# Local attention stage: the batch loop written out, key copies ahead of exponents in two tiles, half a chunk of the gate matmul set later

### Which function is being tuned?

```python
def _layer(x, wqkv, qs, ksc, wo, lg, lb, w1, b1, w2, b2):
    h = shift_token(x)                        # second half of the columns one token later
    q, k, v = jnp.split(h @ wqkv, 3, axis=-1) # 8 heads of 64
    q = l2norm(q) * qs
    k = l2norm(k) * ksc
    q, k = rotary_xpos(q, k)
    o = local_attention(q, k, v)              # windows of 128: own and previous, softmax
    x = x + o @ wo
    h = shift_token(x)
    h = (h - mu) / jnp.sqrt(var + 1e-05) * lg + lb
    h = h @ w1 + b1
    a, g = jnp.split(h, 2, axis=-1)
    h = a * jax.nn.gelu(g, approximate=False)
    x = x + h @ w2 + b2
    return x
...
x = x + _L1_ffn_ref(_layernorm(x, axis=-1), ...)   # the two layers
```

### What does the change do?

All five engines' `Fori` loops over the batches become Python loops, so that the four iterations are written out with constants in place of the register. In tiles 0 and 1 ScalarE copies the next tile's turned queries and keys ahead of the first half of the exponents of the odd half tile, not between its halves. The value half of chunk 0 leaves tile 6; its two matmuls are made in tile 7, one ahead of and one behind the heads' outputs (`times_v`) of the even half tile.

```diff
-                with sp.Fori(0, BATCH) as b:
+                for b in range(BATCH):
...
-                with gp.Fori(0, BATCH) as b:
+                for b in range(BATCH):
...
                     for m, done in ((0, g_done), (1, a_done)):
-                        for k in range(DC):
-                            ins = pe.matmul(a[:, m * 512:m * 512 + GW], w1[:, k, 1 - m, ch * P:(ch + 1) * P], HN[:, k, q * GW:(q + 1) * GW],
-                                            start=(k == 0), stop=(k == DC - 1))
+                        if m == 0 or j:
+                            for k in range(DC):
+                                gate_part(q, ch, m, k, a, done)
+
+                def gate_part(q, ch, m, k, a, done):
+                    ins = pe.matmul(a[:, m * 512:m * 512 + GW], w1[:, k, 1 - m, ch * P:(ch + 1) * P], HN[:, k, q * GW:(q + 1) * GW],
+                                    start=(k == 0), stop=(k == DC - 1))
+                    if k == DC - 1:
                         ins.then_inc(done.sem, 1)
...
-                with pe.Fori(0, BATCH) as b:
+                for b in range(BATCH):
...
+                            if n + 1 == N:
+                                gate_part(0, 0, 1, 0, QK, a_done)
                             times_v(2 * n)
+                            if n + 1 == N:
+                                gate_part(0, 0, 1, 1, QK, a_done)
                             turn_e(2 * n + 1)
...
-                with a.Fori(0, BATCH) as b:
+                for b in range(BATCH):
...
                             keep_e(2 * n)
                             if n + 2 == N:
                                 keep_x(n - 3)
+                            if n < 2:
+                                keep_q(n + 1)
+                                keep_k(n + 1)
                             exp(2 * n + 1, 0, UH // 2)
-                            if n + 1 < N:
+                            if not (n < 2) and n + 1 < N:
                                 keep_q(n + 1)
                                 keep_k(n + 1)
                             exp(2 * n + 1, UH // 2, UH)
...
-                with v.Fori(0, BATCH) as b:
+                for b in range(BATCH):
```

### What did one profiled run look like?

One profiled execution on the slowest core, in us unless ns is written; L12 is line 12 of the kernel. 1 busy time (PEld: TensorE's weight loads), 2 busy tenths in 40 slices (PEclk: granted clock), 3 DMA queues, 4 the chain that ended last, 5 costly groups with the idle time before them and its releaser, 6 DMA issues. The chain is left out here.

```text
span 3098.9 us, 53976 instructions
## 1 busy us (share of the span) xinstructions
PE 2914.5 (94%) x18140; PEld 1919.1 (62%) x18141; DVE 1750.9 (56%) x4996; ACT 1470.1 (47%) x4052; POOL 704.2 (23%) x896
## 2 busy tenths in 40 slices
PE   8979999996999997999969999999999999999997
PEld 4547777774666665777736566565656656556564
DVE  5546666664222226777757375564746547464664
ACT  5546666662111114666636364462635536364462
POOL 5511222111000004333123032231413213131221
PEclk9989999998999998999989999999999999999999
DMA  4472322231000002111030111102011110111102
GB/s 129 128 256 71 100 69 91 71 108 33 24 22 24 22 10 66 34 41 41 12 109 10 48 36 45 54 10 76 8 43 55 52 33 10 41 57 52 33 11 74
DMA packets 154230, 171.17 MB, mean 55 GB/s; under 512 B 34081, under 2 KB 142933, under 8 KB 149749
## 3 DMA queue, kind: packets, MB, share of 16 engines
q1 hardware_dynamic: 149173, 149.38, 16.2%
q0 software_dynamic: 4800, 18.49, 1.7%
HBM read 104.72 MB, written 54.71 MB: 51 GB/s over the span
## 5 line engine op out<-in xcount | busy, mean ns | idle before, releaser
L2710 DVE CUSTOM_DVE_ANT_0 s_SBE<-s_SC,s_mask,s_rn 128x256 f32<-128x256 f32 (+1 forms) x512 | 208.0, 460 | 153.0 <-issue 153.0
L2473 ACT ACTIVATE s_SBE<-s_SBE,s_nm 128x256 f32<-128x256 f32 (+1 forms) x512 | 248.3, 490 | 86.7 <-DVE s_nm L2710 86.5
L2098 POOL TENSOR_TENSOR s_rn<-s_ssm,s_mhalf 128x16 f32<-128x16 f32 x66 | 191.6, 2904 | 381.5 <-DVE s_ssm L2618 381.5
L1688 ACT ACTIVATE s_E<-s_SC,s_mn 128x154 f32<-128x154 f32 x512 | 193.9, 391 | 138.3 <-DVE s_mn L1735 138.3
L1246 PE MATMUL s_A<-gate_up,s_XT 128*128 x560 | 254.8, 598 | 2.8 <-ACT s_XT L1299 2.8
L2169 PE MATMUL s_QK<-s_wqkv,s_XTA 128*128 128x512 f32 x528 | 255.1, 612 | 1.0 <-DMA s_wqkv<-in_wqkv 1.0
L943 ACT ACTIVATE s_E<-s_E,s_pm 128x1178 f32<-128x1178 f32 x128 | 162.4, 1270 | 46.0 <-DVE s_pm L1069 46.0
L1305 ACT ACTIVATE s_SG<-s_A 128x512 f32<-128x512 f32 x70 | 41.8, 597 | 296.2 <-PE s_A L1246 296.1
L838 PE MATMUL s_T<-ident,s_E 128*128 128x128 f32 (+1 forms) x1280 | 178.3, 278 | 1.4 <-ACT s_E L943 1.1
L1316 DVE COPY s_HT<-s_T 128x512 f32<-128x512 f32 x70 | 48.4, 691 | 222.8 <-PE s_T L1261 222.8
L838 PEld LDWEIGHTS s_T<-ident,s_E 128*128 128x128 f32 (+1 forms) x1280 | 135.9, 137 | 61.5 <-ACT s_E L943 49.8
(11 more groups left out here) (321 smaller groups left out, 6445.8 us busy)
## 6 DMA issues: line engine op xcount, KB each, us to landing
scratch_regions<-s_zero SPq DMA_DIRECT2D x32, 516.0 KB, 5.4
s_w<-in_w SPq DMA_DIRECT2D x9, 1368.0 KB
s_wqkv<-in_wqkv SPq DMA_DIRECT2D x8, 1536.0 KB, 7.1
s_X<-in_x SPq DMA_DIRECT2D x64, 128.0 KB, 2.6
gate_up<-in_gate_up SPq DMA_DIRECT2D x8, 1024.0 KB, 19.2
scratch_x<-s_X SPq DMA_DIRECT2D x64, 128.0 KB, 2.1
s_wo<-in_wo SPq DMA_DIRECT2D x9, 512.0 KB, 7.2
s_X<-scratch_regions SPq DMA_DIRECT2D x35, 129.0 KB, 2.1
```

The costliest lines, as they stand in the source:

```text
L1688: a.activation(E[:, g % 2, k, i * NCTX:(i + 1) * NCTX], SC[g % 2][:, k, i * NCTX:(i + 1) * NCTX], ACT.Exp, scale=-1.0, bias=mn[:, g % 2, 2 ...
L2098: gp.tensor_tensor(rn[:, n % 2, :, :].rearrange("p h a -> p (h a)"), ssm[:], mhalf[:], ALU.pow).then_inc(rn_ready.sem, 1)
L2473: ins = a.activation(E[:, g % 2, h, keys], SM[:, g % 2, h, keys], ACT.Exp, scale=-1.0, bias=nm[:, g, h:h + 1], accum_out=den[:, g, h:h + 1])
L2710: ins = v.tensor_tensor_reduce(SM[:, g % 2, h, skip:], SC[:, h % 2 * 512 + h // 2 * 2 * P + skip:h % 2 * 512 + (h // 2 + 1) * 2 * P], mask ...
```

### What were the times without the change?

| what | before |
|---|---|
| median of 3 runs | 3099.08 us |
| profiled execution, its time and its span | 3100.69 us, span 3098.9 us |
| TensorE matmuls busy, whole span | 2914.5 us, 94% |
| VectorE, ScalarE, GpSimd busy | 56%, 47%, 23% |
| pass 1783.20 to 1971.50: TensorE busy, granted clock | 182.18 us, 1.00 |
| pass 1971.50 to 2159.00: TensorE busy, granted clock | 180.14 us, 0.98 |
| 1970 to 1980 and 1980 to 1990: granted clock | 0.80 and 0.86 |
| VectorE idle before its first instruction after the branch at about 1971 us | 3.94 us |
| ScalarE's key copy for tile 7 of the first pass ends; the scores that need it start | 1698.97 us; 1700.60 us |
| DMA, mean over the span | 55 GB/s |

### Faster or slower?

New time over old: 0.9855, so faster.

The changed kernel takes 3054.66 us (median of 4 runs, 3053.3 to 3056.81) against 3099.68 us for the kernel before beside it. The ratio is 0.9855, with a 95% interval of 0.9841 to 0.987: 1.45% faster, 45 us. The forecast was 3067 us with a range of 3056 to 3080. The direction and the three places were right, the size was too small, and the median lies just under the range.

The account below looks back on a forecast made before the run. The prediction took TensorE to bound the local stage, about the last 1,500 us. Loop edges, turned rows and value half sum to 12 + 13 + 7 = 32 us, giving 3067 us, range 3056 to 3080.

Parts of the forecast that it names:

- the three places: Loop edges at the branch back, key waits in the first tiles, and tile 7's gaps filled from tile 6: 12, 13, 7 us.
- the loops' term: At the loops' branch back, each branch costs about 3.7 to 4.2 us; three go, about 12 us.
- TensorE bounds the stage, so a removed wait comes off the end: Local stage, about the last 1,500 us: TensorE nearly always busy; removed waits shorten the end unless the next wait takes them.
- The copies of turned rows, 13 of 15.9 us: First tiles: key copies go before exponents already late from VectorE, taking 13 us of TensorE's 15.9 us wait.
- the list of 13 waits: TensorE's waits for the keys to be copied, all in the first tiles: 13 cases, 15.9 us in all.
- The value half, 0.85 us a pass: Two matmuls of 0.45 us leave tile 6 for two tile 7 gaps of about 0.55 us: 7 us over eight passes.
- The feared way to the other side: Written-out code stops for fetching at some twelve places, 4 us each: 48 us lost, near 3115 us; slower chance 0.03.

### Why was the prediction right in kind and too small in size?

**The main cause.** The kernel became 45 us faster (3099.68 to 3054.66 us, ratio 0.9855, interval 0.9841 to 0.987) because three kinds of stops left TensorE, which bounds this stage. The loops written out took 21 us off alone (3077.94 against 3099.16 us), the key and query copies ahead of the exponents 19 us alone (3079.78 us), the moved value half 10 us alone (3089.41 us). Counted in the traces from the stage's first scores on, the three alone give 20.0 + 17.7 + 8.6 us, and the whole change 46.2 us. The forecast had 12 + 13 + 7 = 32 us. The step that failed is the size of all three terms, of the loops' term most: it took 12 us where the loops alone bring 20.0 us.

That the three alone add up to the whole is in part chance. In tile 1 the loops gave 0.14 us and the copies 1.57 us a pass alone, and both together 1.57 us, as they shorten the same wait. In return, behind the branches the copies gain 0.7 us each time in tile 0 once the stop there is gone (9.04 to 8.34 us) and 0.3 us on average with it, and the value half gives 1.53 us in tile 6 with the loops written out and 1.40 us without.

**TensorE bounds the stage, so a removed wait comes off the end: right.** Between the stretches that the change touches, tiles 2 to 5 keep their lengths to 0.03 us in every pass, and no wait of TensorE grew by what another lost, but for a new one of 0.24 us in tile 6 when the value half was moved alone.

**A loop's branch costs about 4 us, 12 us in all: right for the branch, too small for the loops.** The extra time in the first tile behind the three branches was 3.8, 4.5 and 5.0 us, 13.4 us together. The forecast took one of the three (3.7 to 4.2 us) for all, and the others are dearer. The mechanism is VectorE's branch. VectorE was idle for 3.94 us between its last instruction before the branch and its first behind it; TensorE's second scores waited 3.05 us for it, and then TensorE's granted clock was 0.50 (1.2 GHz) for 5 us. With VectorE's loop alone written out the second scores come 2.56 us after the first (5.68, 5.52 and 5.68 us before) and the clock stays at 1.00, with weights still loading at 290 GB/s. So of the 13.4 us 9.2 are the stop itself (3.12 + 2.96 + 3.12). The rest lies behind it, where the clock was low: the four query and key matmuls ahead of tile 1's scores took 2.43, 3.29 and 3.62 us behind the three branches, and 1.88 us with VectorE's loop written out. That single change brought 17 of the 21 us (3082.53 us; 16.2 of 20.0 us in the traces). The Trainium skill (Runtime: NRT & Kernel Launch, Instruction fetch mechanics) says that a taken branch to a target outside the fetched pages stalls the engine until they are brought in. VectorE's 3.94 us with nothing to wait for agree with that, and so does the instruction queue: behind each branch one packet of 8 KB came in that does not come with VectorE's loop written out (the first at 1973.32 us, within the stop). That the 3.94 us are the time of this fetch, and how much of them is due to the weights that filled the DMA engines to 85% at that moment, no run here shows.

The remaining 6.6 us of the loops were missing in the forecast. Every pass got about 0.21 us shorter in tile 0 and 0.14 us in tile 1, 3.0 us in sum, and not with VectorE's loop alone. They lie mainly on TensorE's own wait for the copied keys and queries: ScalarE's copies come at the same place as before, but the scores follow the end of the key copy by 0.10 us in place of 0.23 us, as the register instruction that stood between TensorE's two waits is gone. That is 0.13 of each; the other 0.07 us in tile 0 lie ahead of its second scores, and no run took them apart. The last 3.5 us lie late in the passes and at their edges. Of them 2.5 us came with VectorE's loop alone: 1.1 us in TensorE's waits for VectorE's last product of the gated layer (3.4 to 2.3 us in sum), and 1.2 us ahead of a pair of transposes of the normalised rows, which come 0.3 us sooner in each odd pass; what holds these was not tried. About 1.1 us is TensorE's own branch: from the start of the last matmul ahead of one to the first scores it took 0.55 to 0.88 us, and written out 0.31 us.

**The copies of turned rows, 13 of 15.9 us: right mechanism, wrongly discounted.** They brought 17.7 us in the trace when made alone. Tile 1 gained 1.57 us in each of eight passes and tile 0 0.83 us in each of the five passes that no branch precedes, slightly more than the listed waits of 1.5 and 0.77 us. The exponents behind the copies had been waiting 3.07 us for VectorE, as the forecast said, so they lost nothing. There was no later wait to take the 3 us that were held back. Moreover, the list of 13 waits counted only what stood clear: behind the three branches tile 0 shows no wait for the keys, as TensorE's own matmuls ahead of them took longer there. With the branches gone too, tile 0 behind a branch is as short as elsewhere (8.34 us against 8.44 us).

**The value half, 0.85 us a pass: wrong size, twice over.** The forecast took the half for two instructions of 0.43 us; the row it read had seven instructions for a little less than the whole chunk, which is two matmuls in the source for each half and two instructions for each matmul. So 1.72 us were moved. And it took two gaps in tile 7 of about 0.55 us each from the waits listed (0.55 and 0.46 us in a pass). From start to start the two gaps are 0.72 and 0.62 us, and a third of 0.66 us, which had not been counted, shrank as well. The three took in 1.4 of the 1.72 us. Tile 6 got 1.40 us shorter and tile 7 0.31 us longer, 1.09 us a pass in place of 0.85 us. In tile 6 the key copy was no longer early enough, and 0.24 us of a new wait came; the forecast had checked that copy against scores moved up by 0.9 us and not by 1.7. So the 1.09 us are the 1.41 us that the gaps took in, less 0.32 us that tile 6 lost to the key copy. The Trainium skill (Perfetto Trace Analysis, Summary: the profiler window per engine type) says that TensorE's instructions are reported to an estimated end. This trace agrees: the last matmul ahead of a wait is drawn 0.16 us past the point where the next could have started (0.38 us for two transposes that take 0.22 us), so such a listed wait is about that much too short.

**The feared way to the other side, stops in the written-out code: did not happen.** From the stage's first scores on, TensorE in the changed kernel has no wait for which the profile shows no cause, and the instruction queues moved 3.11 MB against 3.30 MB over the whole run. From these totals the looped code was fetched anew in each iteration as well.

### What carries over to other kernels?

Read the first instructions of every engine behind a hardware loop's branch: an idle engine that waits for nothing there, and another that waits for it, is most of what the loop costs (here one engine's loop brought 16.2 of 20.0 us). The rest is paid in every iteration: instructions that work out what to wait for, between the end of a wait and the work of the engine that bounds the stage. Where an engine copies what the bounding engine needs next, put that copy ahead of work that waits for a third engine. And size the gaps to be filled from start to start, and the filling by the instructions in the trace rather than by the calls in the source.

### What did the runs show of the hardware?

- One branch of VectorE left it idle for 3.94 us, whereas TensorE's own, for the same change of iteration, left 0.26 us of idle time. The trace's records of branch instructions show why they can differ. TensorE's branch is recorded from 1967.25 us on and 3.40 us long, while matmuls issued ahead of it still ran, until 1970.75 us. VectorE's is recorded at 1970.88 us with nothing left in front of it but the instruction that had just begun, and its next record comes at 1975.16 us. That the queued matmuls hide TensorE's stop is read from this order; no run changed it. ScalarE's took 2.6 us, while ScalarE had 7.89 us to wait for VectorE anyway, and GpSimd's and SyncE's 0.3 us.
- A stop of 3 us in TensorE, within 5 us in which it was busy for 2.63 us, was followed by 5 us at a granted clock of 0.50. With 3.90 and 3.87 of 5 us busy in the same place the clock stayed at 1.00.
- Between the end of a key copy and the scores that waited for it TensorE took 0.23 us with a register instruction between its two waits and 0.10 us without one.
- Behind the branches the same instructions took 13.07 to 14.26 us in the kernel before, a scatter of over 1 us. With the loops written out and nothing else they took 9.04 us all three times.
